# DMA transposes in place of TensorE transposes for six gathered tiles of a dense graph product

## What was changed

The tiles 2 to 7 of the second factor are turned by two DMA transposes each, issued on SyncE's queue, from the gathered tile (`b_ring`) straight into `sel_b`. Their TensorE transposes and the copies on ScalarE and VectorE are gone. TensorE waits for the DMA's semaphore; the gather of tile c waits until tile c-2 has been turned. Tiles 0 and 1 are as before.

```diff
@@ plan of the PSUM banks
-            bk.plan(f"selB0_{c + 1}", 4)
+            if c == 0:
+                bk.plan("selB0_1", 4)
...
+        def turned(c):
+
+            return sem(f"b_turned{c % 3}"), 32 * (c // 3 + (1 if c % 3 == 2 else 0))
@@ SyncE
             def rows_out(l):
 
                 for c in range(TL[l]):
+                    if l == 1 and 2 <= c + 2 < 8:
+                        turned_rows(c + 2)
                     sp.wait_ge(*at("unit", l, c + 1))
                     sel_read(sp, l, c)
                     sp.dma_start(at_dram[l][c * P:(c + 1) * P, :], aT[l][:, c, :]).then_inc(sem("aT_out"), 16)
...
+            def turned_rows(c):
+
+                sp.wait_ge(sem(f"b_in{c % 2}"), 32 * (c // 2 + 1))
+                if c >= 3:
+                    for half in range(2):
+                        bk.wait_full(sp, f"sel0_{c - 3}_{half}")
+                for j in range(2):
+                    sp.dma_start_transpose(sel_b[c % 3][j], b_ring[c % 2][j]).then_inc(sem(f"b_turned{c % 3}"), 16)
@@ GpSimd
             def gather_b0(c):
-                if c >= 2:
+                if 2 <= c < 4:
                     bk.wait_full(pool, f"selB0_{c - 2}", 3)
+                elif c >= 4:
+                    pool.wait_ge(*turned(c - 2))
@@ ScalarE (VectorE alike)
-                sel_b0(c + 1)
+                if c == 0:
+                    sel_b0(1)
                 sel0_out(c, [0])
...
             for c in range(2, 8):
-                if c < 7:
-                    sel_b0(c + 1)
                 sel0_out(c)
@@ TensorE
                 if ks[0] == 0:
-                    for q in range(4):
-                        bk.wait_read(pe, f"selB0_{c}", q)
+                    if c < 2:
+                        for q in range(4):
+                            bk.wait_read(pe, f"selB0_{c}", q)
+                    else:
+                        pe.wait_ge(*turned(c))
...
-                sel_b0(c + 1)
+                if c == 0:
+                    sel_b0(1)
...
             for c in range(2, 8):
-                if c < 7:
-                    sel_b0(c + 1)
                 sel_product(c, [0, 1])
```

More of the change, by code:

```diff
@@ L866, in sel_b0 @@
             def sel_b0(c):
-                if c >= 3:
-                    for half in range(2):
-                        bk.wait_full(act, f"sel0_{c - 3}_{half}")
                 for q in range(2):
@@ L1218, in sel_b0 @@
             def sel_b0(c):
-                if c >= 3:
-                    for half in range(2):
-                        bk.wait_full(dve, f"sel0_{c - 3}_{half}")
                 for q in range(2):
@@ L1247, in _ @@
             for c in range(3, 8):
-                sel_b0(c)
                 add_rows(1, c - 2)
```

## What the kernel has to compute

```python
def _augment(A):
    n = A.shape[0]
    I = jnp.eye(n, dtype=A.dtype)
    Aa = A + I
    return Aa @ Aa * (1.0 - I)

def _topk_pool(x, A, p):
    score = jnp.tanh(x @ p / jnp.linalg.norm(p))
    k = int(np.ceil(RATIO * x.shape[0]))
    vals, perm = jax.lax.top_k(score, k)
    xn = x[perm] * vals[:, None]
    An = A[perm][:, perm]
    return (xn, An, perm)
...
A = adj
for i in range(1, DEPTH + 1):
    A2 = _augment(A)
    x, A, perm = _topk_pool(x, A2, pool_w[i - 1])
    x = _bn(jax.nn.relu(_gcn(x, A, conv_w[i], conv_b[i])), bn_g[i], bn_b[i])
    ...
```

## The kernel as it stood

| | us |
|---|---|
| time, median of 3 runs | 803.39 (802.67 to 805.15) |
| time of the profiled execution | 804.47 |
| span of that execution in the profile | 802.7 |
| PE busy | 725.9 (90% of the span) |
| PE busy in the product (L1654), 768 matmuls | 167.4 |
| ScalarE, VectorE, GpSimd busy | 227.0, 279.4, 147.4 |

### One profiled run, no edit

One profiled execution on the slowest core, in us unless ns is written; L12 is line 12 of the kernel. 1 busy time (PEld: TensorE's weight loads), 2 busy tenths in 40 slices (PEclk: granted clock), 3 DMA queues, 4 the chain that ended last, 5 costly groups with the idle time before them and its releaser, 6 DMA issues.

```text
span 802.7 us, 10401 instructions
## 1 busy us (share of the span) xinstructions
PE 725.9 (90%) x3808; PEld 397.8 (50%) x3808; DVE 279.4 (35%) x722; ACT 227.0 (28%) x426; POOL 147.4 (18%) x133
## 2 busy tenths in 40 slices
PE   3899999989979699999999989789876798998898
PEld 2556554465535555554445456444444343444355
DVE  5777675044375533110011011511233435115601
ACT  4566632122056432111011023520323211112311
POOL 5699800000024250210010000240030000000000
PEclk9999979999989999999999989999898999999799
DMA  8355279997003940410220003269328001100001
GB/s 295 134 189 205 103 313 405 369 324 265 1 1 119 403 135 1 158 60 33 64 78 26 27 27 158 79 226 396 125 72 314 1 1 29 77 1 7 1 1 53
DMA packets 33400, 105.84 MB, mean 132 GB/s; under 512 B 6104, under 2 KB 15216, under 8 KB 30032
## 3 DMA queue, kind: packets, MB, share of 16 engines
q1 hardware_dynamic: 27984, 82.35, 28.1%
q0 software_dynamic: 5376, 22.94, 8.3%
HBM read 75.12 MB, written 46.93 MB: 152 GB/s over the span
## 4 chain that ended last, share of the span: by engine, by line
PE 79%; DVE 9%; ACT 6%; DMA 3%; issue 2%; POOL 1%; DVEq 0%; ACTq 0%; POOLq 0%
PE ps L1401 21%; PE ps L1654 21%; PE ps L1358 6%; PE ps L1556 5%; PE ps L1314 4%; PE ps L1726 4%; PE ps L1354 3%; PE ps L1746 2%; PE ps L1509 2%; PE ps L1321 2%; PE ps L1387 2%; PE ps L1639 1%; ACT mid L817 1%; DMA big<-adj_unit,perm 1%; ACT mid L698 1%
## 5 line engine op out<-in xcount | busy, mean ns | idle before, releaser
L1401 PE MATMUL ps<-big,mid 128*128 128x512 f16 (+1 forms) x768 | 178.0, 391 | 7.4 <-DVE mid L967 2.6
L1654 PE MATMUL ps<-big 128*128 (+1 forms) x768 | 167.4, 379 | 2.4 <-DVE big L1224 2.0
L1401 PEld LDWEIGHTS ps<-big,mid 128*128 128x128 f16 (+1 forms) x768 | 76.3, 100 | 101.6 <-issue 22.0
L1654 PEld LDWEIGHTS ps<-big 128*128 (+1 forms) x768 | 74.7, 98 | 91.2 <-issue 2.9
L682 ACT ACTIVATE mid<-ps 128x512 f32<-128x512 f32 (+2 forms) x53 | 30.0, 590 | 245.3 <-PE ps L1654 137.7
L1321 PE MATMUL ps<-ident,ones 128*128 128x512 f16 x224 | 57.5, 400 | 0.4 <-DVE big L1126 0.4
L1556 PE MATMUL ps<-mid,big 128*128 128x512 f32 (+1 forms) x84 | 44.7, 638 | 10.1 <-ACT big L784 8.8
L1358 PE MATMUL ps<-mid 128*128 128x512 f32 x96 | 51.6, 620 | 0.0
L987 DVE SCALAR_TENSOR_TENSOR big<-ps,big 128x512 f16<-128x512 f32 x64 | 41.8, 686 | 25.3 <-ACT big L718 25.3
L577 POOL TENSOR_TENSOR mid<-mid 128x2048 f32<-128x2048 f32 x11 | 49.8, 4525 | 0.0
L1224 DVE COPY big<-ps 128x1024 f16<-128x1024 f16 x16 | 10.4, 687 | 103.6 <-PE ps L1639 103.3
(11 more groups left out here) (209 smaller groups left out, 806.5 us busy)
## 6 DMA issues: line engine op xcount, KB each, us to landing
adjT_part<-big SPq DMA_DIRECT2D x8, 2048.0 KB, 22.1
big<-adjT_part SPq DMA_DIRECT2D x8, 2048.0 KB, 13.2
mid<-in_adj SPq DMA_DIRECT2D x12, 1024.0 KB, 4.8
res<-in_adj SPq DMA_DIRECT2D x4, 1024.0 KB, 4.8
a1T_rows<-mid SPq DMA_DIRECT2D x8, 512.0 KB, 2.6
a_rows<-big SPq DMA_DIRECT2D x8, 512.0 KB, 2.6
x_nat<-in_x SPq DMA_DIRECT2D x4, 256.0 KB, 4.0
features<-mid SPq DMA_DIRECT2D x1, 1024.0 KB, 26.6
```

The costliest lines, as they stand in the source:

```text
L1401: ins = T.matmul(ps[:, q, :], xx[:, k, :], atp[j][:, k, q * 512:(q + 1) * 512], start=start and n == 0, stop=stop and n == len(pairs) - 1, ...
L1654: ins = T.matmul(ps[:, bk.bank(f"sel0_{c}_{half}"), :], sel_b[c % 3][jb][:, k, :], sel_l[jl][:, k, half * 512:(half + 1) * 512], start=sta ...
```

## Expected

TensorE was taken as the limit, running without a gap. About 9.0 us for tiles 3 to 7 and 1 us for tile 2 gave a gain of about 10 us: 793.4 us, 791.5 to 800 in 8 of 10 cases.

## On the chip

The edit saved 1.0% of the run time.

| | before | after |
|---|---|---|
| time, median | 803.03 us (802.48 to 805.15, 4 runs) | 795.77 us (792.9 to 796.08, 4 runs) |
| ratio to before | | 0.9899, 95% interval 0.9873 to 0.9926 |
| span of the profiled execution | 802.7 us | 794.4 us |
| PE, ScalarE, VectorE busy | 725.9, 227.0, 279.4 us | 716.7, 216.2, 269.4 us |

A forecast was written before the change was run, and what follows sets the result against it.

The forecast's parts named there:

- That they were hidden: Copies on ScalarE and VectorE that the change removes: claimed to be hidden already, so no gain was counted for them.
- Tiles 3 to 7: 9.0 us: TensorE's chain of products: taking the transposes off it wins the full price, 5 x 1.79 = 9.0 us.
- Tile 2: 1 us to be won in a pause: Pause before the second halves, which also need VectorE's last first-factor copies, ending at 310.39: about 1 us won.
- The DMA keeps pace: SyncE's queue: a pair of transposes, 1 MB, stays under the 20.7 us of a product, so TensorE runs on.
- Tile 3, the tightest: Second gather lands about 330, product would start near 352, leaving 22 us for its transposes.
- The strongest way to the other side: Transposes write small pieces, 1 MB in 26.6 us: tiles 3 to 7 late, about 821 us; chance of slower 0.19.

## Review

### Why the prediction was right, and where one term missed

The forecast was 793.4 us, 791.5 to 800, from a gain of 10 us; measured are 795.77 us, a gain of 7.3. The path was right, and one of its two terms was wrong by 2.3 us, which the range had room for.

**The main cause.** The time fell because TensorE, which bounds this stage, no longer does the 32 transposes of a tile of the second factor (1.79 us) between two products of 96 matmuls. With as many transposes put back on TensorE, their results unread and the DMA still doing the real ones, the kernel took 803.08 us, 0.9999 of the time before. The copies on ScalarE and VectorE, which fell by about 10 us of busy time each, gave no gain that could be seen: they stayed away in that run too. That they were hidden was a step of the forecast, and it was right.

**Tiles 3 to 7: 9.0 us.** This term was right. Five products in a row took 5 x 20.72 = 103.60 us after the change, and the 5 x 1.79 us of transposes between them were gone.

**Tile 2: 1 us to be won in a pause.** This is the step that failed, in sign too. The forecast said that the matmuls behind this pause (the second halves of the products of tiles 0 and 1) also wait for VectorE's last copies of the first factor, so that only the 1 us between these copies and the matmuls could be won. The start came earlier by 0.4 us alone, as 0.7 us passed between the end of the copies and the first matmul, without a cause that the profile shows. And the forecast put the clock at nothing: the transposes of tile 2 had also kept TensorE at work during that wait. Without them it stood idle for 2.55 us, the granted clock behind the pause was 0.54 for some 3.7 us, and the 192 matmuls of these second halves and of tile 2 took 43.29 us instead of 41.60. So the term was +0.4 - 1.7 = -1.3 us instead of +1, and the sum 7.7 us in the stage instead of 10. With ten matmuls on constants put into the pause the clock stayed at 1.00 and the 192 matmuls took 41.60 us, which shows the pause as the cause of the 1.7 us. The whole kernel took 794.95 us then, not clearly less than 795.77; in the execution that was profiled a later drop of the clock came earlier and took back 1.4 us.

**The DMA keeps pace.** Right, with much room. The forecast gave a pair of transposes 20.7 us; with each pair done twice, one behind the other, a pair was seen to take 6.75 to 7.79 us. Tile 3, the tightest, was issued at 329.60 us (330 in the forecast) and its product began at 353.90, so by that price it lay ready for 16 to 17 us (an estimate). With twice the transposes the kernel took 796.19 us.

**The strongest way to the other side**, transposes at the pace of the store of features, 1 MB in 26.6 us, did not come: 6.75 to 7.79 us a MB is less than a third of that. The transposes do move small packets: the hardware queue has 52,944 packets where it had 27,984, which is 2,080 more for each transpose of 512 KB, about 250 bytes each. That did not make them as slow as the store. The store was a poor measure: its own packets account for a small part of its 26.6 us. These are the DMA queues of the kernel before from 256 to 284 us, in which the store runs (packets, MB, time of the packets as a share of 16 engines' time):

```profile
q0 software_dynamic: 1500, 8.75, 77.5%
q1 hardware_dynamic: 2064, 1.05, 12.5%
```

The store's packets (q1) took 12.5% of 28 us on 16 engines, the work of 3.5 us, while gathers (q0) moved 8.75 MB on the same engines. That the store was slow because of the gathers is a reading of these shares; no run took the gathers away.

### What to carry to other kernels

Where TensorE bounds a stage without a gap, the transposes taken off it were worth their place in the chain (here 1.79 us for 32 fp16 transposes of 128 x 128), and DMA transposes issued more than a product ahead cost nothing here, even when two pairs a tile took about 14 of the 20.7 us of a product. More than that was not tried. Before work is taken out of a pause, ask whether it kept the clock up: look at the granted clock behind the pause, not only at what ends the wait. A gain of clock in one stage is not yet a gain in the total; follow the trace past the next stretch of sparse work. And before a transfer's time is taken as a price, look at what else the DMA engines moved meanwhile.

### What the runs showed of the hardware

- Two DMA transposes of 512 KB each, SBUF to SBUF on one queue, took 6.75 to 7.79 us together, from the first issue to the landing of both (the first pairs of six tiles). Where they kept all DMA engines busy, from 304.9 to 307.4 us after the change, they moved 203 GB/s; stores from SBUF to DRAM that did so, from 106 to 126 us in the kernel before, moved 402 GB/s (packets, MB, time of the packets as a share of 16 engines' time; first the transposes in 2.5 us, then the stores in 20 us):

```profile
q1 hardware_dynamic: 2019, 0.51, 107.4%
q1 hardware_dynamic: 2019, 8.02, 101.8%
```

- The Trainium skill's page "Advanced Engine Details and Errata", section "X-Bar Transpose (TRN2)", calls transposes as fast as regular DMAs. Here they moved half as much per us as these stores, and for this case the measurement decides; a plain copy from SBUF to SBUF, the nearest match, is in none of the runs.
- A pause of TensorE of 2.55 us after work at full clock was followed by about 3.7 us at 0.54 of it. The clock shown during the pause itself was still 1.00; the drop shows only with the matmuls behind it. In the same stage before, with 32 transposes in the pause and two shorter gaps left (0.19 and 0.46 us), the clock stayed at 1.00.
